# Softmax attention of the last layer: scores kept in SBUF with keys on the partitions, one maximum for each query of a tile of 256, and no transposes of the weights

### What is the reference?

```python
def _L3_conv_ref(x, Wt, bt, Wd, bd):
    LATENT = 96
    RDK = LATENT ** 0.5
    B, C, H, W = x.shape
    N = H * W
    t = jnp.einsum('bchw,oc->bohw', x, Wt) + bt[None, :, None, None]
    Q = t[:, :LATENT]
    V = t[:, LATENT:2 * LATENT]
    K = t[:, 2 * LATENT:]
    Qf = Q.reshape(B, LATENT, N)
    Vf = V.reshape(B, LATENT, N)
    Kf = K.reshape(B, LATENT, N)
    score = jnp.einsum('bcq,bck->bqk', Qf, Kf) / jnp.asarray(RDK, x.dtype)
    index = jax.nn.softmax(score, axis=1)
    out = jnp.einsum('bcq,bqk->bck', Vf, index).reshape(B, LATENT, H, W)
    out = jnp.einsum('bchw,oc->bohw', out, Wd) + bd[None, :, None, None]
    return out + x
```

### What was edited?

The scores are made the other way round: 128 keys on the partitions, 256 queries in the columns, four blocks of keys in a step. ScalarE copies them to a ring of 16 steps in SBUF, and VectorE keeps a running maximum over the steps of a tile of 256 queries. At the end of a tile the maximum is folded to 256 columns, transposed by TensorE, reduced over the keys that are left, multiplied into a diagonal, and spread over all partitions by a matmul with ones. GpSimd (VectorE in the last tile) adds the negated maximum to the kept scores in place, ScalarE takes the exponential in place, and TensorE multiplies with the values as the stationary operand, summed in PSUM over all keys. The division by the sum comes after the output projection. Values and the second half of the queries are projected between the first steps, and ScalarE empties the values.

```diff
-def attention(nc, sem, x, kept, ka, out_stored, out_d):
+def attention(nc, sem, x, kept, ahead, ka, out_stored, out_d):
...
+    TQ = 256
+    NQ = OWN // TQ
+    UB = PAIR // TQ
+    UT = KB // UB
+    UNITS = NQ * UT
     NSLOT = 3
-    NP = 3
+    RING = 16
     VB = PAIR // VS
-    TURN, WEIGH, MERGE, TURN_O, FINISH = 1, 2, 3, 4, 6
-    STEPS = UNITS + FINISH
...
+    EXP, WEIGH = 10, 11
+    DVE_TILE = NQ - 1
...
+    plan = [("k", i) for i in range(KEYS_AHEAD, L // PAIR)] + [("q", 0)]
+    fill = {1 + 2 * i: ("v", i) for i in range(KB // VB)}
+    fill[2 * (KB // VB) + 1] = ("q", 1)
+    for n in range(UNITS + WEIGH + 3):
+        t, u = n // UT, n % UT
+        if u == 1 and 0 < t <= NQ:
+            plan.append(("row", t - 1))
         if n < UNITS:
...
+            plan.append(("s", n))
+        if u == UT - 1 and t < NQ:
+            plan.append(("top", t))
+        if u == 1 and 0 < t <= NQ and n < UNITS:
+            plan.append(("spread", t - 1))
+        if 0 <= n - EXP < UNITS:
+            plan.append(("exp", n - EXP))
+        m = n - WEIGH
+        if 0 <= m < UNITS:
+            plan.append(("weigh", m))
+            if m % UT == UT - 1:
+                plan.append(("sums", m // UT))
+        if n in fill:
+            plan.append(fill[n])
+        if u == 0 and 0 < t <= NQ:
+            plan.append(("turn", t - 1))
+        if u == 1 and 0 < t <= NQ and n >= UNITS:
+            plan.append(("spread", t - 1))
+        if m >= UT and m % UT == 0:
+            plan += [("o", m // UT - 1), ("finish", m // UT - 1)]
...
+    EMPTIED_BY = {"k": "copied", "q": "copied", "v": "copied", "s": "max", "o": "normed"}
...
+        own = ahead.room[:, 0:2 * OWN].rearrange("p (h t) -> p h t", h=2)
...
+        ring = sb("ring", [128, RING, PAIR])
+        peak = sb("peak", [128, PAIR])
+        folded = sb("folded", [128, TQ])
+        neg = sb("neg", [128, 2])
+        diag = sb("diag", [128, 2, 128])
+        ones = sb("ones", [128, 128])
+        den_sel = sb("den_sel", [OC, 128])
+        max_row = sb("max_row", [128, 2, TQ])
+        o_sb = sb("o_sb", [OC, TQ])
+        recip = sb("recip", [128, TQ])
+        out = sb("out", [128, 2, 2, TQ])
         p_s = ctx.enter_context(nc.psum_tensor("h_p_s", [128, NSLOT, PAIR], FP32))
-        p_o = ctx.enter_context(nc.psum_tensor("h_p_o", [128, 2, TT], FP32))
+        p_o = ctx.enter_context(nc.psum_tensor("h_p_o", [128, TT], FP32))
+        p_m = ctx.enter_context(nc.psum_tensor("h_p_m", [128, TT], FP32))
...
+        def under(eng, n, done):
+            r = ring[:, n % RING, :].rearrange("p (k q) -> p k q", k=UB)
+            eng.wait_ge(s["max_row"], n // UT + 1)
+            eng.wait_ge(s["copied"], copy_at[("s", n)])
+            eng.tensor_tensor(r, r, max_row[:, n // UT % 2, None, :].broadcast_to([128, UB, TQ]), ALU.add
+                              ).then_inc(done, 1)
...
+            for n in range(DVE_TILE * UT):
+                under(pool, n, s["less"])
...
-            def weights_of(n):
-                key = ("s", n)
-                i, h = n // PARTS, n % PARTS
-                filled(act, key)
-                act.wait_ge(s["max_bias"], n + 1)
-                if n >= NP:
-                    filled(act, ("t", n - NP))
-                act.activation(prob[:, n % NP, :], slot(key), ACT.Exp, bias=part_bias[:, i, h:h + 1], scale=SCALE
-                               ).then_inc(s["emptied_by_act"], 1)
...
-            def turned(n):
-                key = ("t", n)
-                filled(act, key)
-                freed(act, s["weighed"], n, NP)
-                act.activation(prob_t[:, n % NP, :], slot(key), ACT.Copy).then_inc(s["emptied_by_act"], 1)
...
+            def values_out(i):
+                filled(act, ("v", i))
+                act.activation(va[:, i * VB:(i + 1) * VB, 0:D],
+                               slot(("v", i)).rearrange("p (k c) -> p k c", c=VS)[:, :, 0:D], ACT.Copy
+                               ).then_inc(s["copied"], 1)
+            def keep(n):
+                filled(act, ("s", n))
+                freed(act, s["weighed"], n, RING)
+                act.activation(ring[:, n % RING, :], slot(("s", n)), ACT.Copy).then_inc(s["copied"], 1)
+            def weights(n):
+                if n // UT == DVE_TILE:
+                    act.wait_ge(s["less_last"], n % UT + 1)
+                else:
+                    act.wait_ge(s["less"], n + 1)
+                act.activation(ring[:, n % RING, :], ring[:, n % RING, :], ACT.Exp, scale=SCALE).then_inc(s["exp"], 1)
+            def sums_out(t):
+                act.wait_ge(s["weighed"], (t + 1) * UT)
+                if t:
+                    filled(act, ("o", t - 1))
+                act.activation(o_sb[:, :], p_o[0:OC, 0:TQ], ACT.Copy).then_inc(s["sums"], 1)
...
+            def pick_own(i):
+                cols = slice(i * PAIR, (i + 1) * PAIR)
+                dve.tensor_scalar(own[:, :, cols], x[:, :, cols], pick[:, 0:1], None, ALU.mult).then_inc(s["picked"], 1)
+                for h in range(1, SHARE):
+                    dve.wait_ge(s["picked"], i * SHARE + h)
+                    dve.scalar_tensor_tensor(own[:, :, cols], x[:, :, h * OWN + i * PAIR:h * OWN + (i + 1) * PAIR],
+                                             pick[:, h:h + 1], own[:, :, cols], ALU.mult, ALU.add
+                                             ).then_inc(s["picked"], 1)
...
-                dve.tensor_reduce(part_max[:, i, h:h + 1], slot(("s", n)), AX.X, ALU.max).then_inc(s["max"], 1)
-                dve.wait_ge(s["max"], k)
-                dve.tensor_scalar(part_bias[:, i, h:h + 1], part_max[:, i, h:h + 1], -SCALE, None, ALU.mult
...
+                dve.wait_ge(s["copied"], copy_at[("s", n)])
+                if n % UT == 0:
+                    reach(dve, s["fold"], n // UT, 2, 0)
+                    dve.tensor_copy(peak[:, :], slot(("s", n))).then_inc(s["max"], 1)
+                else:
+                    dve.wait_ge(s["max"], n)
+                    dve.tensor_tensor(peak[:, :], slot(("s", n)), peak[:, :], ALU.max).then_inc(s["max"], 1)
+            def fold(t):
+                dve.wait_ge(s["max"], (t + 1) * UT)
+                dve.tensor_tensor(peak[:, 0:TT], peak[:, 0:TT], peak[:, TT:], ALU.max).then_inc(s["fold"], 1)
+                dve.wait_ge(s["fold"], 2 * t + 1)
+                reach(dve, s["turned"], t, 1, 0)
+                dve.tensor_tensor(folded[:, :], peak[:, 0:TQ], peak[:, TQ:TT], ALU.max).then_inc(s["fold"], 1)
+            def tops(t):
+                dve.wait_ge(s["turned"], t + 1)
+                dve.tensor_reduce(neg[:, :], p_m[:, 0:TQ].rearrange("p (h k) -> p h k", h=2), AX.X, ALU.max, negate=True
+                                  ).then_inc(s["neg"], 1)
+                dve.wait_ge(s["neg"], t + 1)
+                reach(dve, s["spread"], t, 1, 0)
+                dve.tensor_tensor(diag[:, :, :], ident[:, None, :].broadcast_to([128, 2, 128]),
+                                  neg[:, :, None].broadcast_to([128, 2, 128]), ALU.mult).then_inc(s["diag"], 1)
+            def row_out(t):
+                dve.wait_ge(s["spread"], t + 1)
+                reach(dve, s["less"], t - 1, UT, 0)
+                dve.tensor_copy(max_row[:, t % 2, :], p_m[:, TQ:TT]).then_inc(s["max_row"], 1)
...
+                reach(dve, s["normed"], t, 1, 0)
+                dve.reciprocal(recip[:, :], slot(key)[:, TT:TT + TQ]).then_inc(s["recip"], 1)
...
+                dve.tensor_tensor(out[:, t % 2, :, :], slot(key)[:, 0:TT].rearrange("p (m q) -> p m q", m=2),
+                                  recip[:, None, :].broadcast_to([128, 2, TQ]), ALU.mult).then_inc(s["normed"], 1)
+                dve.wait_ge(s["normed"], t + 1)
                 for m in range(2):
-                    ins = dve.scalar_tensor_tensor(out[:, t % 2, m, :], slot(key)[:, m * TT:(m + 1) * TT],
-                                                   bias_o[:, m:m + 1], own[:, m, cols], ALU.add, ALU.add)
...
+                    ins = dve.scalar_tensor_tensor(out[:, t % 2, m, :], out[:, t % 2, m, :], bias_o[:, m:m + 1],
+                                                   own[:, m, t * TQ:(t + 1) * TQ], ALU.add, ALU.add)
+                ins.then_inc(s["out"], 1)
...
+                elif what == "row":
+                    row_out(n)
+                    if n == DVE_TILE:
+                        for m in range(n * UT, (n + 1) * UT):
+                            under(dve, m, s["less_last"])
...
             def scores(n):
                 key = ("s", n)
-                i, h = n // PARTS, n % PARTS
+                t, u = n // UT, n % UT
                 claim(key)
-                for j in range(2):
-                    k = h * PAIR + j * TT
-                    mm = pe.matmul(slot(key)[:, j * TT:(j + 1) * TT], qa[:, i * 128:(i + 1) * 128], ka[:, k:k + TT],
-                                   start=True, stop=True)
+                if u == 0:
+                    pe.wait_ge(s["copied"], copy_at[("q", t * TQ // PAIR)])
```

(55 more changed lines are left out.)

### Where does the old version spend its time?

How to read it: one execution, slowest core, us unless ns; L and a number is a source line. 1 busy time by engine, 2 the same in 40 slices (tenths; PEclk the granted TensorE clock), 3 DMA queues, 4 the chain that set the end, 5 groups by cost and what they waited for, 6 DMA issues and landing times. The chain is left out here.

```text
span 2506.4 us, 31177 instructions; the slowest of 8 cores (2477.7 to 2506.4 us)
## 1 busy us (share of the span) xinstructions
PE 2056.0 (82%) x11878; PEld 1098.2 (44%) x11878; DVE 1779.8 (71%) x1525; ACT 1157.0 (46%) x1874; POOL 1154.4 (46%) x572
## 2 busy tenths in 40 slices
PE   7986368788778888878775749849999999999998
PEld 3332134444444444545443214414333332567776
DVE  1898269999999999999997457761666662134443
ACT  3664356656575757574753020011144546044443
POOL 0242169999999999999996012222200000000000
PEclk9898679999999999999999867875899999589999
DMA  2367973627181617171712956610000000000000
GB/s 62 101 239 235 236 149 95 188 58 198 44 204 43 213 43 206 51 205 51 202 35 55 309 108 105 97 21 0 0 1 1 1 1 1 1 1 7 8 1 13
DMA packets 113763, 224.77 MB, mean 90 GB/s; under 512 B 43744, under 2 KB 48912, under 8 KB 113232
## 3 DMA queue, kind: packets, MB, share of 16 engines
q1 hardware_dynamic: 113616, 222.78, 33.8%
HBM read 151.73 MB, written 71.01 MB: 89 GB/s over the span
## 5 line engine op out<-in xcount | busy, mean ns | idle before, releaser
L714 POOL TENSOR_TENSOR b_hid<-b_hid,b_c_row 128x1024 f32<-128x1024 f32 x240 | 566.2, 2366 | 50.5 <-ACT b_carry L767 29.5
L860 PE MATMUL b_p_op<-b_diag_b,b_dtx_t 128*128 128x128 f32 x3072 | 396.9, 283 | 165.1 <-DVE b_hid L821 156.9
L860 PEld LDWEIGHTS b_p_op<-b_diag_b,b_dtx_t 128*128 128x128 f32 x3072 | 362.1, 194 | 329.3 <-DVE b_hid L821 184.4
L704 POOL TENSOR_TENSOR b_inp<-ahead_room,b_b_row 128x1024 f32<-128x1024 f32 x192 | 454.5, 2367 | 8.9 <-DMA b_b_row<-row_scratch 8.9
L899 PE MATMUL b_p_y<-b_hid,kept_ident 64*64 64x512 f32 x3072 | 373.2, 596 | 7.1 <-POOL b_hid L714 6.2
L821 DVE TENSOR_TENSOR_SCAN b_hid<-b_decay,b_carry,b_p_op 128x1024 f32<-128x1024 f32 x144 | 336.0, 2333 | 2.7 <-PE b_p_op L860 1.5
L821 DVE TENSOR_TENSOR_SCAN b_hid<-b_p_op,b_carry,b_inp 128x1024 f32<-128x1024 f32 x144 | 336.4, 2336 | 0.0
L767 ACT ACTIVATE b_carry<-b_hid 128x1 f32<-128x1 f32 x384 | 76.3, 199 | 336.1 <-DVE b_hid L821 332.4
L1615 DVE TENSOR_REDUCE g_part_max<-g_p_s 128x1 f32<-128x1024 f32 x128 | 155.4, 1221 | 98.2 <-PE g_p_s L1722 97.2
L763 ACT ACTIVATE b_decay<-ahead_room,ahead_a_neg 128x1024 f32<-128x1024 f32 x192 | 217.7, 1134 | 0.0
L763 ACT ACTIVATE b_p_op<-ahead_room,ahead_a_neg 128x1024 f32<-128x1024 f32 x192 | 211.6, 1102 | 0.1
(11 more groups left out here) (215 smaller groups left out, 2995.3 us busy)
## 6 DMA issues: line engine op xcount, KB each, us to landing
b_c_row<-row_scratch SPq DMA_DIRECT2D x80, 512.0 KB, 16.7
b_b_row<-row_scratch SPq DMA_DIRECT2D x64, 512.0 KB, 16.7
xs_scratch<-a_xs SPq DMA_DIRECT2D x16, 768.0 KB, 5.7
dt_scratch<-a_dt SPq DMA_DIRECT2D x16, 768.0 KB, 7.0
dtx_scratch<-a_dtx SPq DMA_DIRECT2D x16, 768.0 KB, 5.8
ahead_room<-dt_scratch SPq DMA_DIRECT2D x24, 512.0 KB, 3.6
ahead_room<-dtx_scratch SPq DMA_DIRECT2D x24, 512.0 KB, 3.6
ahead_room<-xs_scratch SPq DMA_DIRECT2D x24, 512.0 KB, 5.5
```

The lines of the kernel that those rows point to most:

```text
L704: pool.tensor_tensor(inp[:, turn % NI, :], dtx[:, g % 2, :], b_row[:, i, :], ALU.mult).then_inc(s["input_pool"], 1)
L714: pool.tensor_tensor(h, h, c_row[:, i, :], ALU.mult).then_inc(s["product_pool"], 1)
L860: mm = pe.matmul(p_op[:, u % NS, block_of(b)], dtx_t[:, g % 2, block_of(b)], diag_b[:, k, block_of(b)], start=True, stop=True)
```

### What were the times without the change?

| what | value |
|---|---|
| time, median of 3 runs (lowest, highest) | 2501.51 us (2491.27, 2533.82) |
| span of the profiled execution, slowest core | 2506.4 us |
| busy over the whole span: PE, DVE, ACT, POOL | 2056.0, 1779.8, 1157.0, 1154.4 us |
| first key projection of this layer starts | 2131.31 us |
| the 128 matmul instructions of the values | 42.95 us |
| first scores start, first weighted sum starts | 2198.68 us, 2211.84 us |
| last weighted sum ends, output store issued | 2493.95 us, 2502.92 us |
| ScalarE, one pass over 128x1024: exponential, copy | 1.11 us, 1.02 us |

### What was predicted before the run?

The prediction took TensorE's own work to bound the kernel: 54 us saved in the steps, less 8 us for maxima and output, plus 6 us at start and end, gives 52 us less, 2450 us, range 2426 to 2489.

### What happened to the run time?

Run time went down by 2.4%.

The kernel with the change took 2436.52 us (median of four executions, 2431.27 to 2438.04), the kernel before 2498.11 us on the same chip. The ratio is 0.9759, with a 95% interval of 0.9733 to 0.9784: faster by 2.4%. In some executions the cores of one die run at a lower clock and take some per cent longer; the ratios leave these out while the printed medians take them in, so a ratio need not be median over median.

A forecast was written before the change was run, and what follows sets the result against it.

The forecast's parts named there:

- TensorE sets the end: In the last layer's loop, TensorE, busy 99.71 of 100 us before the change, was taken to set the end.
- The step of 3.54 us, 54 us less in all: Loop step of scores and weighted sums, about 1.77 us each: 3.54 us instead of 4.38, 64 steps, 54 us less.
- loads of weights hide behind 256 columns: In the loop's matmuls, a load's 110 ns was to hide behind 221 ns of streaming 256 columns.
- the slower outcome that it named: Loop loads not hidden: 331 ns a matmul, 5.3 us a step, 59 us more, about 2560 us; slower by over 2%: 0.08.
- Turning, spreading and the output, 8 us more: At tile ends: turning and spreading maxima adds about 5 us, the output's third matmul and smaller tiles 3 us.
- GpSimd's subtraction fits inside a step: In the loop, GpSimd subtracts the maximum in 2.37 us per 128x1024 pass, inside a step; VectorE does the last tile.
- The half clock costs about what it did: Before the loop, the value projection ran at clock 0.50; the cost of this was to stay about the same.
- a fuller start and a shorter end together: Values projected between the first scores start the loop fuller, and the last output is shorter: 6 us gained.

### Why was the prediction right, and where it was off?

The prediction was 2450 us, a gain of 52 us, and 62 us came, inside the range. The main cause is the one it named: the loop was bound by TensorE's own sum, and 512 transposes of the weights left it. A step fell from 4.38 to 3.46 us, and 64 times 0.92 is 58.9 us of the 61.7 us by which the last layer became shorter. With eight transposes added again to each of the 64 steps of the new loop, and nothing waiting for them, the layer took 53.8 us more.

- **That TensorE sets the end, before and after: right.** It was busy 99.71 of 100 us in the old loop and 40.00 of 40 us in the new one.
- **The step of 3.54 us, 54 us less in all: right in kind, too small by 5 us.** It took 221 ns for an instruction of 256 columns, somewhat over half of the 435 ns for 512; the half, 217.5 ns, would have given 3.48 us. Eight such instructions take 1.73 us, 216 ns each, so the step is 3.46 us.
- **That loads of weights hide behind 256 columns: right, and the slower outcome that it named fell with it.** That one had 331 ns for each instruction and about 2560 us. The old weighted sums, with 97 columns behind a load of 128, took 110 ns an instruction. At the rate of the scores, 0.85 ns a column, 97 columns would take 82 ns, so by this reading the load was the bound there; no run tried another load. The Trainium skill, on its page "TensorE: Matmul & The Clock Gate", section "LDWEIGHTS (loading the stationary operand)", puts a load at the number of its columns over 1.2 in ns, 107 ns for 128; the trace's 110 ns agrees.
- **Turning, spreading and the output, 8 us more: measured 5.2 us.** After the change they are 0.22, 0.45 and 1.30 us a tile, eight times 1.97 or 15.8 us. Before, the four outputs cost 2.64 us each over plain steps, 10.6 us. Turning and spreading came at 5.4 us, as forecast (5); the outputs, for which it added 3 us, cost no more than before.
- **That GpSimd's subtraction fits inside a step: right.** It took 2.40 us of 3.46. Done on VectorE instead, it added 1.0 us to one step in six of the eight tiles, because it stood ahead of the diagonal of the maximum, and 1.4 us at the end: the layer took 7.5 us more. What the prediction left out is that GpSimd's passes hold up VectorE: on one core of eight the layer took 319.5 us instead of 314.5 for it.
- **"The half clock costs about what it did": wrong.** This is the step that failed. The granted clock over the first 100 us of the layer rose from 0.62 to 0.73. With all values projected first in the new kernel it was 0.64, and the layer took 6.5 us more, with the same instructions and the same idle time of TensorE, 13.3 us. So putting values between scores is worth 6.5 us, nearly all of it by the clock: the values and the second half of the queries took 18 us less, and the scores between them 12 to 13 us more. The prediction had 6 us for a fuller start and a shorter end together; the sum of these and of the values' order is 8 us.

Together: 58.9 - 5.2 + 6.5 is 60.2 us, and 1.5 us is left for the start and the end of the loop.

The prediction added up TensorE's work and asked about no chain of waits, and so it did not see what the new order of work gives besides. In the old kernel with seven of eight transposes left out, 47 us of TensorE were gone, and the layer was only 29.2 us shorter. The scores, maximum and exponential of one step, then the copy and weighted sum of the step before it, which ScalarE takes behind that exponential, form a chain of 7.6 us over two steps, 3.8 us a step, just below the 4.38 us that had hidden it. With the weighted sum one step later, the plain steps fell from 3.84 us in the mean to 3.62 and the layer by 11.5 us more. The new kernel has ten steps between scores and weights, and no such chain shows in it: on the slowest core TensorE is busy 176.00 of 176 us in the loop.

### What carries over to other kernels?

Before work is taken off the engine that sets the step, add up the chain that a result runs through in the steps in flight, and take in the order of each engine's queue. Here the chain stood only 0.6 us a step under the bound. With it 18 of the 47 us that the transposes were worth did not come, and one more step of lag gave back 11.5 of them. What the new layout saved are the transposes: the weighted sum itself costs nearly the same either way, 1.76 us as sixteen instructions of 97 columns and 1.73 us as eight of 256. Work that runs at a low clock may be worth mixing with other matmuls, and the granted clock in windows of a few us shows it: here the projections of values and queries gained more than the scores between them lost, and the layer took 6.5 us less. Work handed to an idle engine can still hold up another one, so look at all cores.

### What did the runs show of the hardware?

The granted clock stayed at 0.50 (1.2 of 2.4 GHz) through 43 us of value projections in which TensorE was never idle, in the kernel before (busy 42.90 of 42.9 us) as in the new one with all values first (43.00 of 43). With the values in four blocks between scores it was 1.00, 0.70, 1.00 and 0.69 in the mean over the blocks of values, and 0.51 to 0.56 over the blocks of scores ahead of them; a block is 6 to 8 us long. The Trainium skill, on its page "TensorE: Matmul & The Clock Gate", section "What's actually happening", says that the clock follows how busy TensorE has been recently. The trace agrees in that the clock changes with what ran just before; but TensorE was busy without a gap in nearly all of these blocks, so busy time as the profile counts it does not tell these two kinds of work apart.

VectorE's additions of 128x256, two in a row, with two operands in SBUF, while GpSimd subtracts in SBUF, as the timeline of the kernel after has them:

```profile
2241.75 9.68 POOL L1914 TENSOR_TENSOR h_ring<-h_ring,h_max_row 128x1024 f32<-128x1024 f32 x4
...
2244.42 4.78 DVE L2045 SCALAR_TENSOR_TENSOR h_out<-h_out,h_bias_o,ahead_room 128x256 f32<-128x256 f32 x2
```

And the same instructions over the whole kernel, by line (duration in ns, min/median/max), first in the kernel after and then with the subtraction on VectorE:

```profile
L2045 DVE SCALAR_TENSOR_TENSOR h_out<-h_out,h_bias_o,ahead_room x16: 479/2289/2589, 2244.4 to 2432.2; 128x256 f32<-128x256 f32 x16
```
```profile
L2043 DVE SCALAR_TENSOR_TENSOR h_out<-h_out,h_bias_o,ahead_room x16: 479/482/485, 2257.6 to 2451.8; 128x256 f32<-128x256 f32 x16
```

A median of 2289 ns became 482 ns once GpSimd was silent. The running maximum, with one operand in PSUM and one in SBUF, took 1223 ns in both. The Trainium skill, on its page "SBUF — State Buffer", section "SBUF: two separate sides", says that a VectorE operation with two inputs in SBUF and a GpSimd operation that reads SBUF exclude each other for a whole instruction. The trace agrees: two additions in a row took 4.78 us, the time of two GpSimd passes of 2.4 us.

On the core shown this cost nothing, as VectorE had time left. On core 7 it did. There two additions in a row took 7.31 us in the same place of a tile. The longest single one took 6.92 us, near three passes, while half of the sixteen took 0.48 us. The running maxima then came late, and TensorE waited for them to empty the slots (the second row: in total, times, longest):

```profile
2268.73 7.31 DVE L2045 SCALAR_TENSOR_TENSOR h_out<-h_out,h_bias_o,ahead_room 128x256 f32<-128x256 f32 x2
...
PE h_p_s L2109 <- DVE h_peak L2008: 3.9, 5, 0.8
```

In the step behind these additions TensorE started its scores 0.9 us late. No other core of this execution shows such a wait: the layer took 319.5 us on core 7 and 313.8 to 314.5 us on the rest. Core 7 ended at 2436.0 us, 0.3 us ahead of the slowest core. With the subtraction on VectorE the cores agree within 0.7 us.

A reciprocal of 128x256 from PSUM took 1.76 us, where a multiplication of 128x512, with one operand in PSUM, took 0.69 us. The value projections took 192 ns an instruction at the full clock (6.13 us for 32), though they load 128 columns and stream 96, and the old weighted sums, with 128 and 97, took 110 ns; what makes that difference was not tried.
